# Two groups of router logits side by side in layer 1's tiles 0 and 1, and one gather moved ahead of the down projection

## What was changed

Three things move. In tile 1's down projection, the transposes of tile 0's first pair of groups and the logits of its groups 2 and 3 stand together ahead of step 8 (before: ahead of steps 6, 7 and 8). In gate and up of d = 1, tile 1's logits of groups 0 and 1 stand together ahead of step 3 (before: steps 2 and 3), those of groups 2 and 3 ahead of step 6, behind the transposes (before: transposes at 4, logits at 5 and 6). Tile 2's group 1 is gathered into the buffer mb2 directly behind group 0, once tile 1's logits are done, and the other gathers of the down projection go behind steps 3, 6, 9, 12, 15 and 17 (before: 3, 6, 8, 10, 12, 15 and 17). One buffer fewer is needed.

```diff
-        mby = [sb(f"mby{i}", [P, GB, C, Z], F32, r_y + i * MBYTES) for i in range(6)]
+        mby = [sb(f"mby{i}", [P, GB, C, Z], F32, r_y + i * MBYTES) for i in range(5)]
...
             if t == 2 and g == 0:
                 return mb0, mb0_in, 64 * 5
+            if t == 2 and g == 1:
+                return mb2, mb2_in, 64 * 3
             if t == 3 and g == 3:
                 return mb1, mb1_in, 64 * 3
-            i = g - 1 if t == 2 else g + 3
+            i = g - 2 if t == 2 else g + 2
             return mby[i], mby_in[i], 64
...
             pool.wait_ge(z_done, 2 * G)
             gather(2, 0)
-            for step, t, g in ((3, 2, 1), (6, 2, 2), (8, 2, 3), (10, 3, 0), (12, 3, 1), (15, 3, 2), (17, 3, 3)):
+            gather(2, 1)
+            for step, t, g in ((3, 2, 2), (6, 2, 3), (9, 3, 0), (12, 3, 1), (15, 3, 2), (17, 3, 3)):
...
-                if d and f in (2, 3, 5, 6):
-                    pe_logits(pe, 1, (0, 1, None, 2, 3)[f - 2])
-                if d and f in (4, 7):
-                    pe_wht(pe, 1, (f - 4) // 3)
+                if d and f == 3:
+                    pe_logits(pe, 1, 0)
+                    pe_logits(pe, 1, 1)
+                if d and f == 6:
+                    pe_wht(pe, 1, 0)
+                    pe_logits(pe, 1, 2)
+                    pe_logits(pe, 1, 3)
+                if d and f == 7:
+                    pe_wht(pe, 1, 1)
...
-                if t and f == 6:
+                if t and f == 8:
                     pe_wht(pe, 0, 0)
-                if t and f in (7, 8):
-                    pe_logits(pe, 0, f - 5)
+                    pe_logits(pe, 0, 2)
+                    pe_logits(pe, 0, 3)
```

More of the change, by code:

```diff
@@ L241, in build @@
         ds_out, ds_in = sem("ds_out"), [sem(f"ds_in{i}") for i in range(4)]
-        mby_in = [sem(f"mby_in{i}") for i in range(6)]
+        mby_in = [sem(f"mby_in{i}") for i in range(5)]
         out_done, last_out = sem("out_done"), sem("last_out")
```

## The program it belongs to

```python
# layer 0: a state-space convolution along the channels, then a gated FFN
y = conv(x, kernel(log_dt, C, A), lengths) + D * x     # masked by length
h = silu(y @ W_gate.T) * (y @ W_up.T)                  # 512 -> 1376
x = x + h @ W_down.T                                   # 1376 -> 512
# layer 1: one 512x512 weight per sequence, then a top-1 router over 8 experts of rank 16
z = einsum('bsi,boi->bso', x, weight[adapter_ids])
logits = z @ route_w.T
route_weight = one_hot(argmax(logits)) * max(logits)   # 8 experts
wh = route_weight[..., None] * einsum('bsd,erd->bser', z, A)
x = x + einsum('bser,eor->bso', wh, Bw)
```

## Baseline

| what | value |
|---|---|
| time, median of 3 runs | 445.33 us (445.0 to 447.3) |
| profiled execution | 445.89 us, its span 444.2 us |
| granted clock of TensorE, mean | 0.997 of full speed |
| TensorE busy | 434.3 us, 98% |
| VectorE, ScalarE, GpSimd busy | 67%, 43%, 33% |
| chain that ended last | PE 90%, DMA 6%, DVE 1% |
| a 128x512 matmul in the chain of gate and up | 0.23 us |
| HBM traffic from 368 to 421 us | 290 to 413 GB/s, mostly near 400, DMA engines busy nine tenths or more |
| a load of down weights (dw<-ws_dram, 256 KB) | 8.4 us median from issue to landing |

### One profiled run, no edit

One profiled execution on the slowest core, in us unless ns is written; L12 is line 12 of the kernel. 1 busy time (PEld: TensorE's weight loads), 2 busy tenths in 40 slices (PEclk: granted clock), 3 DMA queues, 4 the chain that ended last, 5 costly groups with the idle time before them and its releaser, 6 DMA issues.

```text
span 444.2 us, 7601 instructions
## 1 busy us (share of the span) xinstructions
PE 434.3 (98%) x2640; PEld 366.7 (83%) x2640; DVE 297.8 (67%) x545; ACT 192.2 (43%) x365; POOL 144.7 (33%) x194
## 2 busy tenths in 40 slices
PE   8998999999999999999999999999999999999995
PEld 8997999888888888788887888888888888886884
DVE  7933756678878776676743667685676679984645
ACT  4724222566656664453411444454454444433200
POOL 0114322288566460011030765542224000243101
PEclk9999999999999999999999999999999999999998
DMA  8997997356636454879687486451124075899713
GB/s 263 416 372 258 358 351 243 123 213 205 224 120 243 180 189 141 325 236 371 196 279 262 150 282 203 149 183 57 40 97 146 10 266 175 285 348 391 299 49 143
DMA packets 36952, 98.18 MB, mean 221 GB/s; under 512 B 4500, under 2 KB 9396, under 8 KB 35508
## 3 DMA queue, kind: packets, MB, share of 16 engines
q1 hardware_dynamic: 30932, 78.71, 50.3%
q0 software_dynamic: 5440, 18.94, 12.1%
q10 hardware_dynamic: 544, 0.07, 0.1%
HBM read 79.93 MB, written 17.78 MB: 220 GB/s over the span
## 4 chain that ended last, share of the span: by engine, by line
PE 90%; DMA 6%; DVE 1%; SPq 1%; issue 0%; ACT 0%
PE bk L1546 16%; PE bk L1547 16%; PE bk L1548 16%; PE bk L1834 9%; PE bk L1639 5%; PE bk L1640 5%; PE bk L1641 5%; PE bk L1467 4%; PE bk L1726 3%; PE bk L1802 3%; PE bk L1728 3%; PE bk L1727 3%; DMA we_sb<-we 2%; DMA dw<-ws_dram 2%; DMA k_dram<-k_sb 2%; DMA toep<-k_dram 1%
## 5 line engine op out<-in xcount | busy, mean ns | idle before, releaser
L1546 PE MATMUL bk<-y_hi,w_hi 128*128 128x512 f32 x308 | 120.8, 392 | 0.1
L1548 PE MATMUL bk<-y_hi,w_lo 128*128 128x512 f32 x308 | 119.9, 389 | 0.0
L1547 PE MATMUL bk<-y_lo,w_hi 128*128 128x512 f32 x308 | 119.9, 389 | 0.0
L1546 PEld LDWEIGHTS bk<-y_hi,w_hi 128*128 128x128 f32 x308 | 57.8, 188 | 13.5 <-issue 1.6
L1548 PEld LDWEIGHTS bk<-y_hi,w_lo 128*128 128x128 f32 x308 | 57.8, 188 | 12.1
L1547 PEld LDWEIGHTS bk<-y_lo,w_hi 128*128 128x128 f32 x308 | 57.8, 188 | 11.6
L769 DVE TENSOR_TENSOR w_lo<-stage,w_hi 128x512 fp32r<-128x512 f32 (+1 forms) x44 | 29.4, 667 | 42.0 <-ACT w_hi L1164 41.9
L1371 POOL TENSOR_TENSOR sums<-stage 128x256 f32<-128x256 f32 x22 | 17.6, 800 | 81.2 <-DMA stage<-wgu 69.7
L1834 PE MATMUL bk<-uy,toep 128*128 x256 | 39.2, 314 | 2.3 <-DMA toep<-k_dram 2.2
L1403 POOL DMA_DIRECT2D mb<-aw_dram x40 | 21.6, 540 | 59.6 <-issue 36.7
L1834 PEld LDWEIGHTS bk<-uy,toep 128*128 128x128 f32 x256 | 37.1, 191 | 4.4 <-issue 2.7
(11 more groups left out here) (155 smaller groups left out, 746.7 us busy)
## 6 DMA issues: line engine op xcount, KB each, us to landing
stage<-wgu SPq DMA_DIRECT2D x22, 512.0 KB, 3.3
ds<-ds_dram SPq DMA_DIRECT2D x22, 512.0 KB, 4.9
mb<-aw_dram POOLq DMA_DIRECT2D x40, 272.0 KB, 4.4
toep<-k_dram SPq DMA_DIRECT2D x16, 512.0 KB, 5.8
mby<-aw_dram POOLq DMA_DIRECT2D x24, 272.0 KB, 6.2
ds_dram<-wd_pair SPq DMA_DIRECT2D x11, 512.0 KB, 2.9
dw<-ws_dram SPq DMA_DIRECT2D x21, 256.0 KB, 8.4
we_sb<-we SPq DMA_DIRECT2D x5, 1024.0 KB, 10.6
```

The costliest lines, as they stand in the source:

```text
L1546: pe.matmul(bank[:, :], w_hi[:, f % 2, w, rows], y_hi[:, y, c, :], start=(start and c == 0), stop=False, skip_group_check=True)
L1547: pe.matmul(bank[:, :], w_hi[:, f % 2, w, rows], y_lo[:, y, c, :], start=False, stop=False, skip_group_check=True)
L1548: last = pe.matmul(bank[:, :], w_lo[:, f % 2, w, rows], y_hi[:, y, c, :], start=False, stop=(c == 1), skip_group_check=True)
```

## Measured

New time over old: 0.9947, so faster.

The changed kernel takes 443.19 us (median of 8 runs, 442.19 to 444.6); before, measured beside it, takes 445.12 us (8 runs, 444.08 to 447.56). The ratio is 0.9947, with a 95% interval of 0.9924 to 0.9969: faster by about half a per cent. The difference of the medians is 1.93 us.

What follows compares the result with a forecast made beforehand. TensorE was taken to set the end nearly everywhere, busy 98% of the span with 90% of the chain. The terms 1.1 + 0.2 + 0.7 - 0.4 = 1.6 us off 445.3 gave 443.7 us, between 442.2 and 445.6.

Steps and rivals of the forecast that it cites:

- The pairing: Logits in tile 1's down projection and gate and up: a pair costs 0.36 us less; three new pairs save 1.1 us.
- the transposes beside logits: On TensorE, the transposes now stand beside logits in two places, which may save another 0.2 us.
- The stall given back: Step 3: a waiting gather delays GpSimd's sums and so ScalarE's copy of base to about 290 us; 0.4 us charged.
- The feared 1.5 us in each of steps 3 and 4: Strongest opposite case: late sums stall steps 3 and 4 while the weight wait stays, 447.0 us; chance of slower 0.08.
- The wait for weights: Down projection of tiles 2 and 3: moving one of seven gathers removes most of TensorE's 0.8 us wait, 0.7 us.

## Looking back

### Why the prediction was right, and where its sizes were off

The forecast was 443.7 us, 1.6 us off 445.3, by shorter logits, a smaller wait for weights and a small stall given back. Measured were 443.19 us, 1.93 us under the 445.12 us timed beside it, with a ratio of 0.9947 (0.9924 to 0.9969). The forecast had given a gain of over half a per cent only 0.27 and one within it 0.65; the measured 0.53% lies on that line, and its interval on both sides. That the sum came so near is in part luck, as its terms are off in both directions.

**Main cause.** Two independent parts bring about 0.9 us each. Standing the logits in pairs takes the stretch of TensorE's time that holds them from 99.8 to 98.9 us. It was 98.90 to 98.94 us in all four traces with pairs and tile 1's gathers at their old steps, and 99.78 to 99.87 us in the three without pairs. Moving and spacing the gathers takes what follows, down projection and end, from 120.6 us (three traces: 120.5 to 120.6) to 119.7 us (three traces: 119.5 to 119.8). A fourth trace with the changed gathers, of an execution with a long wait, has 122.8 us. With the pairs alone the kernel took 444.48 us against 445.06 (ratio 0.9977 to 1.0004, which by itself does not exclude no change), with the gathers alone 444.00 us (0.9957 to 0.9991).

**The pairing, forecast at 1.1 us, and the transposes beside logits, forecast at 0.2 us.** Right for the pairing, not for the transposes. Two lone groups cost 2.58 us and a pair 2.22 us: the groups overlap a little (2.02 us instead of two times 1.09), and only one matmul of 0.43 us stands behind them. Three new pairs give 1.08 us. The logits stretch without the stall is 98.57 us against 99.80 us with the old places, 1.23 us less. The transposes gave almost nothing of it: they cost TensorE 0.23 us alone and 0.22 us beside logits, some 0.03 us less for the two places that moved. The other 0.1 us is spread over small differences of spacing and not explained. By the Trainium skill (TensorE: Matmul & The Clock Gate, Step-by-step: what each phase is for), back-to-back matmuls hide each other's drain, where an isolated one pays for it. The trace agrees in that a steady 128x512 matmul costs 0.23 us of the chain though one is recorded as 0.39 us long. That the first one behind the logits costs 0.43 us is measured, but no run shows its cause.

**The stall given back, charged at 0.4 us.** Right in its path and nearly in its size. GpSimd's sums for step 4 stood behind a gather that waited for the first logits of step 3; ScalarE split them ahead of its copy of base, and the last block of step 3 started 0.3 us late. With the last two gathers of tile 1 issued one weight step later, the stall was gone and the stretch 0.33 us shorter. The sums were quicker than charged: complete at 287.6 us (286.89 and 0.74), 5.3 us behind the first gather's issue and not 6.3, and the copy came at 288.20 us instead of about 290, but the block also wanted it earlier, as this profiled execution ran 0.8 us ahead from the start. The feared 1.5 us in each of steps 3 and 4 did not come.

**The wait for weights, forecast at 0.7 us.** This term was somewhat small (0.9 us measured), and its reason, one gather of 1.1 MB taken out of seven, is at most a part. It was sized from the recorded wait of 0.8 us, but by the starts of its matmuls TensorE lost 1.5 us at the loads of down weights in that execution, and 0.6 us in the changed kernel's, and this is the whole difference of the down stretch. What the forecast missed is that GpSimd could not keep the old steps: from the third on, gathers followed each other every 4.6 us, so they and the weights together wanted, as an estimate from their sizes and spacings, 435 GB/s of engines that carried at most 402 GB/s in any 12 us window of this stretch. The changed kernel has all but the last wait for their steps again, up to 7.4 us apart. That loads then land sooner is shown weakly: the median from issue to landing is 6.7 to 8.4 us in three traces with the old gathers and 6.4 to 6.6 us in four with the new ones. With the gather taken out but the others left at their old steps, they were back to back again, and down projection and end took 120.1 us in one execution, between the two. How much is traffic and how much spacing stays open. The Trainium skill (DMA: Bandwidth & Descriptors, on issuing engines not being separate DMA queues) says that transfers issued by GpSimd and by SyncE run on the same 16 DMA engines and interleave there. The trace agrees: from 388 to 404 us in the changed kernel GpSimd's queue has 56% and SyncE's 44% of a full set of engines, so a gather takes from what weights get.

**The wait was not removed.** It became 0.28 us in the profiled execution and came at another load. In two variants with the same gathers of tiles 2 and 3 it was 0.42 us at the old load and, in the other, too short to be recorded. With the gathers alone, one execution waited 1.80 us there, ran the next eight matmuls at half clock and took 447.01 us, where the median was 444.00.

**What stays unexplained.** TensorE reaches the first logits inside tile 1's down projection at 222.5 to 224.1 us in eight traces whose instructions up to there are the same; its waits for toep ahead of them vary from 1.1 to 2.4 us. That is as large as each part of the gain, and is why one pair of profiles (2.6 us apart) overstates it. One semaphore fewer in the kernel before (445.65 against 445.28 us) and one more in the changed one (442.76 us) rule out their number as the cause.

### What to carry to other kernels

Price a change of the kind of matmul by the slow matmul behind the group as well as by the group, and stand groups of the odd kind together where their inputs are ready. Then ask what each wait that now comes later holds up in every in-order program: a gather that waits can carry sums, splits and copies behind it into TensorE's path; put the work that others need ahead of it. When transfers are tied to steps of another engine, look whether they really wait for those steps; if the idle time before them says "issue", their spacing is that of the issuing engine, and the listed steps do not set it.

### What the runs showed of the hardware

- One gather costs GpSimd 4.56 us though it issues only four transfers: 2.25 us for reading four adapter numbers and 2.31 us for issuing, about 0.6 us each.
- A wait of 1.80 us was followed by a granted clock of 0.50 for about 3.4 us, eight matmuls at a spacing of 0.43 us: the wait cost nearly twice its length. A wait of 0.82 us, in the kernel before, was followed by matmuls at 0.23 us again, with one slow one between. But a recorded wait is less than what it costs: here the start behind it came 0.99 us later than even spacing, and the next matmul 0.11 us later.
- The stretch of about 99 us that holds the logits repeats within 0.1 us between traces with the same logits. What follows, with full DMA engines, differs by 0.3 us between traces with the same gathers, and once by 3.
